# Overlapping both borders of a mixture layer: the batch before it and the attention behind it

### What is the reference?

```python
def reference(x, ctx_2048, mask, g_xattn, g_ffn, ...):        # x, ctx: 16 x 128 x 256, float32
    x = x + tanh(g_xattn[0]) * xattn0(layernorm(x), ctx_2048, mask)   # 16 heads of 8, channel-first
    x = x + tanh(g_ffn[0]) * mixture(layernorm(x))
    x = x + tanh(g_xattn[1]) * xattn1(layernorm(x), ctx_2048)         # 16 query, 4 key heads of 128
    x = x + tanh(g_ffn[1]) * bitlinear_ffn(layernorm(x))
    return x

def mixture(x):                                     # 2048 rows of 256, 8 experts, 2 for each row
    shared = (silu(x @ sh_gate_w.T) * (x @ sh_up_w.T)) @ sh_down_w    # 704 wide
    top_v, top_i = top_k(softmax(x @ router_weight.T), 2)
    combine = (one_hot(top_i, 8) * (top_v / top_v.sum(-1))[..., None]).sum(1)
    for e in range(8):                                                # 176 wide
        gate, up = split(x @ gate_up_proj[e].T)
        out += (silu(gate) * up @ down_proj[e].T) * combine[:, e:e + 1]
    return out + sigmoid(x @ shared_gate_w.T) * shared

def xattn1(x, ctx):
    q, k, v = rms_norm(x @ Wq, q_norm_w), rms_norm(ctx @ Wk, k_norm_w), ctx @ Wv
    return softmax(q @ k.T * 128 ** -0.5) @ v @ Wo                    # by heads

def weight_quant(w):                                # for the three weights of bitlinear_ffn
    scale = 1.0 / clip(mean(abs(w)), 1e-5)
    return round(clip(w * scale, -1, 1)) / scale
```

### What was edited?

At the first border, the last batch's way out (heads to DRAM and back, sums, factors, POOL's addition, statistics, normalisation) moves from the end of `attention0` into `mixture`, beside the transposes and logits of the other row blocks. The normalised rows of batches 0 to 14 are made inside `attention0`, twelve of them one batch ahead of its end, in the space that held its context. The router's constants, the first four weight pieces of the mixture and the split of the router come earlier too. The shared expert takes the four groups in the order 2, 3, 0, 1, and the last group turned is the one with the last batch.

The rounding of the last layer's weights leaves the first border: it is done in 12 pieces of 512 columns, one in each of the steps 2 to 13 of `attention1`, where each piece takes two passes of ACT and one of DVE.

At the second border, the block of the mixture ends without waiting for the last stores (POOL waits for them ahead of its gathers). The first context is loaded ahead, its key and value projections run before the gathered rows are there, and the projections of batch 0 use two more banks. Six pieces of the weights instead of four are loaded and split among the expert rows, and the other four are split after batch 0's queries.

```diff
-    c_all = sb("ctx", [P, B, D])
+    c_all = mix["xn"]
...
-            for b in range(-4, B + 3):
+            for b in range(-4, B + 1):
                 if ready(b - 2):
                     load_factor(b - 2)
-                if ready(b - 1):
+                if ready(b - 1) and b < B:
...
-            for j in range(M_STAGES):
-                sp.dma_start(shared["stage"][:, W_COLS * j:W_COLS * (j + 1)], shared["mix_dram"][j]).then_inc(shared["mix_staged"][j], 16)
+                if b == 2:
+                    for n in ("router", "upper", "rank", "tile_rank"):
+                        sp.dma_start(mix[n], mix[n + "_dram"]).then_inc(shared["mix_in"], 16)
+                j = b - (B - M_STAGES)
+                if 0 <= j < M_STAGES:
+                    sp.dma_start(shared["stage"][:, W_COLS * j:W_COLS * (j + 1)], shared["mix_dram"][j]).then_inc(shared["mix_staged"][j], 16)
...
-                nc.vector.bn_stats(shared["stats"][:, n, :], xres[:, n, :])
+                return nc.vector.bn_stats(shared["stats"][:, n, :], xres[:, n, :])
+
+            def aggregate_out(first, end):
+                for n in range(first, end):
+                    last = nc.vector.bn_aggr(mix["mv"][:, n, :], shared["stats"][:, n, :])
+                last.then_inc(s["aggr_done"], 1)
+
+            def normalise_out(first, end):
+                wait(dve, s["root_done"], 2 if end <= EARLY_ROWS else 4)
+                for n in range(first, end):
+                    nc.vector.tensor_scalar(mix["xn"][:, n, :], xres[:, n, :], mix["mv"][:, n, 0:1], mix["rstd"][:, n:n + 1],
+                                            ALU.subtract, ALU.mult)
+
+            def split_router():
+                wait(dve, shared["mix_in"], 64)
+                nc.vector.tensor_copy(mix["router_r"][:, :, 0, :], mix["router"]).then_inc(s["bit_chain"], 1)
...
-            def round_bit_weights(i):
-                w = bit_f[:, i, :]
-                if i == 2:
-                    wait(dve, s["bit_chain"], 3)
-                    nc.vector.tensor_scalar(w, w, bit_scale[:, i:i + 1], ROUND, ALU.mult, ALU.add).then_inc(s["bit_scaled"], 1)
-                wait(dve, s["bit_scaled"], i + 1)
-                nc.vector.tensor_scalar(w, w, ROUND + 1, ROUND - 1, ALU.min, ALU.max).then_inc(s["bit_chain"], 1)
-                if i == 2:
-                    wait(dve, s["bit_chain"], 6)
-                    nc.vector.tensor_scalar(shared["bit_w"][i][:], w, ROUND, None, ALU.subtract)
...
+                if b == B - 2:
+                    wait(dve, s["aggr_done"], 1)
+                    aggregate_out(0, EARLY_ROWS)
+                    split_router()
                 if b == B - 1:
-                    for i in range(3):
-                        round_bit_weights(i)
+                    normalise_out(0, EARLY_ROWS)
+                if b == B:
+                    wait(dve, s["aggr_done"], 3)
+                    aggregate_out(EARLY_ROWS, B - 1)
+                    normalise_out(EARLY_ROWS, B - 1)
...
-            for i in range(2):
-                round_bit_weights(i)
-            for i in range(2):
-                place_bit_weights(i)
...
+def early_weight(shared, part, j):
+
+    if j < 4:
+        return shared["early_" + part][:, 1024 * j:1024 * (j + 1)]
+    whole = shared["x_" + part + "1"] if j == 4 else shared["h_" + part]
+    return whole[:].rearrange("p k t -> p (k t)")
...
-    ORDER = 2, 3, 0, 1, 2, 3
+    shared["y_stored"] = y_stored
+    ORDER = 0, 1, 2, 3, 0, 1
+    SHARED_ORDER = 2, 3, 0, 1
...
+            uses = 16 * (B // 2)
+            sp.wait_ge(last_of["out_done_sem"], B)
+            sp.dma_start(last_of["out_dram"].rearrange("u p t -> p u t"), last_of["heads_out"][:]).then_inc(last_of["out_stored_sem"], 16)
+            sp.wait_ge(last_of["out_stored_sem"], uses)
+            src = last_of["out_dram"]
+            for name, rows in (("total", bass.AP(src.tensor, src.offset + HD0 * D, [[16 * D, HEADS0], [32, HD0], [1, 32]])),
+                               ("val", bass.AP(src.tensor, src.offset, [[16 * D, HEADS0], [D, HD0], [1, D]]))):
+                sp.dma_start(last_of[name][:], rows).then_inc(last_of[name + "_in_sem"], 16)
+            sp.wait_ge(s["last_chain"], 2)
+            sp.dma_start(last_of["factor_dram"], last_of["factor"][:]).then_inc(last_of["factor_stored_sem"], 16)
+            sp.wait_ge(last_of["factor_stored_sem"], uses)
+            src = last_of["factor_dram"]
+            sp.dma_start(last_of["spread"][:], bass.AP(src.tensor, src.offset, [[D, HEADS0], [0, HD0], [1, D]])).then_inc(last_of["spread_in_sem"], 16)
...
+                if i >= 13 and (i - 13) % 4 == 0 and i < 13 + 4 * EARLY:
+                    load_att(C_STAGES + (i - 13) // 4)
+                if i == ROW_TILES:
+                    sp.dma_start(shared["ctx0"][:], shared["ctx_dram"][0]).then_inc(shared["ctx_in0"], 16)
...
-            for b in range(B):
-                last = nc.vector.bn_aggr(mv[:, b, :], stats[:, b, :])
-            chain("row_means", last)
-            normalise(0)
-            normalise(1)
...
             split_weights(0)
+            dve.wait_ge(last_of["total_in_sem"], 16 * (B // 2))
+            nc.vector.reciprocal(last_of["inv"][:], last_of["total"][:]).then_inc(s["last_chain"], 1)
+            dve.wait_ge(s["last_chain"], 1)
+            nc.vector.scalar_tensor_tensor(last_of["factor"][:], last_of["inv"][:], gates[:, 0:1], last_of["mask_out"][:, B - 1, :],
+                                           ALU.mult, ALU.mult).then_inc(s["last_chain"], 1)
             split_low(2)
+            split_weights(1)
+            dve.wait_ge(s["last_chain"], 4)
+            nc.vector.bn_stats(stats[:, B - 1, :], xres[:, B - 1, :]).then_inc(s["last_chain"], 1)
+            dve.wait_ge(s["last_chain"], 5)
+            nc.vector.bn_aggr(mv[:, B - 1, :], stats[:, B - 1, :]).then_inc(s["last_chain"], 1)
+            dve.wait_ge(s["last_chain"], 8)
+            nc.vector.tensor_scalar(xn[:, B - 1, :], xres[:, B - 1, :], mv[:, B - 1, 0:1], rstd[:, B - 1:B],
+                                    ALU.subtract, ALU.mult).then_inc(s["xn_v"], 1)
             split_low(3)
...
+            one = slice(B - 1, B)
+            pool.wait_ge(last_of["val_in_sem"], 16 * (B // 2))
+            pool.wait_ge(last_of["spread_in_sem"], 16 * (B // 2))
             settle()
-            nc.gpsimd.tensor_scalar(rstd[:], mv[:, :, 1], LN_EPS, 1.0, ALU.add, ALU.mult).then_inc(s["xn_p"], 1)
-            pool.wait_ge(s["xn_p"], 1)
+            nc.gpsimd.tensor_tensor(last_of["weighed"][:], last_of["val"][:], last_of["spread"][:], ALU.mult).then_inc(s["last_chain"], 1)
+            pool.wait_ge(s["last_chain"], 3)
             settle()
-            nc.gpsimd.tensor_tensor(rstd[:], rstd[:], half_neg[:], ALU.pow).then_inc(s["rstd_done"], 1)
-            pool.wait_ge(s["rstd_done"], 2)
+            nc.gpsimd.tensor_tensor(xres[:, B - 1, :], xres[:, B - 1, :], last_of["weighed"][:], ALU.add).then_inc(s["last_chain"], 1)
+            pool.wait_ge(s["last_chain"], 6)
             settle()
-            for i in range(4):
-                b = TILES * ORDER[i] + 3
-                nc.gpsimd.tensor_scalar(xn[:, b, :], xres[:, b, :], mv[:, b, 0:1], rstd[:, b:b + 1],
-                                        ALU.subtract, ALU.mult).then_inc(s["xn_p"], 1)
-            pool.wait_ge(s["xn_p"], 5)
-            pool.wait_ge(s["xn_v"], 12)
+            nc.gpsimd.tensor_scalar(rstd[:, one], mv[:, one, 1], LN_EPS, 1.0, ALU.add, ALU.mult).then_inc(s["last_chain"], 1)
+            pool.wait_ge(s["last_chain"], 7)
+            settle()
+            nc.gpsimd.tensor_tensor(rstd[:, one], rstd[:, one], half_neg[:, one], ALU.pow).then_inc(s["last_chain"], 1)
+            pool.wait_ge(s["xn_v"], 1)
...
-EARLY = 4
+EARLY = 6
...
+            def load_bits(b):
+                wait(sp, s["bit_act"], 2 * b.number - 6)
+                sp.dma_start(bits[b.parity][:], shared["bit_dram"][b.plus(-2).number]).then_inc(bit_in[b.parity], 16)
...
-            step(fixed(-2), do_b=False, do_a=False)
-            step(fixed(-1), do_b=False, loading=True)
-            wait(pe, s["hi_w"], PIECES)
-            wait(pe, s["lo_w"], PIECES)
+            first = fixed(0)
+            wait(pe, s["ctx_in0"], 16)
+            turn_first(cbuf[0], 2, tr[0]).then_inc(s["ctx0"], 1)
+            project(first, 0)
+            project(first, 1)
+            transpose_k(first, False)
+            wait(pe, s["xn_done"], 1)
+            turn_first(xn, 0, tr[1]).then_inc(s["x_tr"], 1)
+            for c in range(2, 6):
+                project(first, c)
+            for i in range(2):
+                transpose_q(first, i)
+            transpose_in(fixed(1))
+            for i in range(2, 4):
+                transpose_q(first, i)
             step(fixed(0), before=False)
...
+            def clamp_bits(b):
+                wait(dve, s["bit_act"], 2 * b.number - 3)
```

(136 more changed lines are left out.)

279 lines of the change are left out of this document (140 added, 139 removed).

### What did one profiled run look like?

One profiled execution on the slowest core, in us unless ns is written; L12 is line 12 of the kernel. 1 busy time (PEld: TensorE's weight loads), 2 busy tenths in 40 slices (PEclk: granted clock), 3 DMA queues, 4 the chain that ended last, 5 costly groups with the idle time before them and its releaser, 6 DMA issues. The chain is left out here.

```text
span 1101.1 us, 20697 instructions
## 1 busy us (share of the span) xinstructions
PE 939.5 (85%) x6663; PEld 731.8 (66%) x6670; DVE 769.4 (70%) x1428; ACT 554.2 (50%) x1067; POOL 352.6 (32%) x487
## 2 busy tenths in 40 slices
PE   2799999986397988999458999999999999985775
PEld 1555555553386877999336888888888888873454
DVE  5788888862466433655347888888888888775886
ACT  1178887776133421566234544544444454443675
POOL 3002221111307500000333444444455444432771
PEclk9999999997578998999768999999999999997999
DMA  3344454421225420354220000000000000000001
GB/s 119 113 156 160 155 171 159 157 67 41 85 58 167 129 77 1 107 159 126 91 77 1 6 17 19 23 15 15 14 14 15 14 14 0 1 1 0 16 29 34
DMA packets 61484, 72.17 MB, mean 66 GB/s; under 512 B 10963, under 2 KB 51876, under 8 KB 61412
## 3 DMA queue, kind: packets, MB, share of 16 engines
q1 hardware_dynamic: 58340, 62.85, 17.9%
q0 software_dynamic: 3072, 8.39, 2.5%
HBM read 37.21 MB, written 21.10 MB: 53 GB/s over the span
## 5 line engine op out<-in xcount | busy, mean ns | idle before, releaser
L493 ACT ACTIVATE a_probs<-a_p 128x512 f32<-128x512 f32 x256 | 140.1, 595 | 56.2 <-PE a_p L301 54.1
L388 DVE TENSOR_REDUCE a_mx<-a_p 128x4 f32<-128x1024 f32 x128 | 153.1, 1218 | 14.7 <-PE a_p L279 14.6
L301 PE MATMUL a_p<-a_stack 32*128 32x256 f32 x512 | 92.7, 329 | 15.8 <-ACT a_probs L493 12.4
L301 PEld LDWEIGHTS a_p<-a_stack 32*128 32x128 f32 x512 | 60.6, 185 | 62.1 <-ACT a_probs L493 43.4
L1668 ACT ACTIVATE c_sq<-c_pj 128x512 f32<-128x512 f32 x80 | 47.8, 597 | 104.8 <-PE c_pj L1349 104.8
L1419 PE MATMUL c_out<-c_late_hi,c_o_hi 128*128 128x256 f32 x256 | 86.9, 340 | 1.7 <-DVE c_o_lo L1560 1.7
L1770 POOL TENSOR_TENSOR c_rms<-c_ms,c_half_neg 128x4 f32<-128x4 f32 x80 | 81.8, 1023 | 12.2 <-POOL c_ms L1767 0.4
L1796 POOL DMA_INDIRECT c_gathered<-results_dram,index x32 | 31.9, 998 | 163.7 <-DVE c_half_neg L1633 156.0
L1775 POOL TENSOR_TENSOR c_probs<-c_probs,c_inv 128x512 f32<-128x512 f32 x64 | 66.3, 1036 | 44.5 <-DVE c_inv L1555 44.5
L1767 POOL TENSOR_SCALAR c_ms<-c_ssq 128x4 f32<-128x4 f32 x80 | 16.3, 204 | 183.9 <-DVE c_ssq L1522 183.8
L279 PE MATMUL a_p<-a_stack 31*128 31x256 f32 x512 | 67.2, 346 | 6.9 <-DVE a_mx L388 4.1
(11 more groups left out here) (293 smaller groups left out, 2720.7 us busy)
## 6 DMA issues: line engine op xcount, KB each, us to landing
a_stack<-a_split SPq DMA_DIRECT2D x48, 256.0 KB
stage<-in_mix_w_dram SPq DMA_DIRECT2D x19, 384.0 KB, 3.3
stage<-in_att_w_dram SPq DMA_DIRECT2D x10, 512.0 KB, 3.6
rows_dram<-a_zeros SPq DMA_DIRECT2D x13, 384.0 KB, 4.0
m_xn<-rows_dram SPq DMA_DIRECT2D x39, 128.0 KB, 2.2
results_dram<-m_xn SPq DMA_DIRECT2D x39, 128.0 KB, 1.7
a_out_dram<-a_heads_out SPq DMA_DIRECT2D x16, 256.0 KB, 2.4
a_bit_f<-in_bit_w_dram SPq DMA_DIRECT2D x12, 256.0 KB, 3.6
```

Of the source, the lines that this page charges most:

```text
L301: last = nc.tensor.matmul(p2[k % 2][:, c * D:(c + 1) * D], stacks[n % SLOTS][rows, g, 1, c * P:(c + 1) * P], stacks[n % SLOTS][rows, g, 0, ...
L388: nc.vector.tensor_reduce(out, p1[pair][:].rearrange("p (i c s) -> p i c s", i=2, c=2), AX.X, ALU.max, negate=True).then_inc(s["max_done"], 1)
L493: nc.scalar.activation(probs[g % 2][:, j, :, :].rearrange("p c t -> p (c t)"), p2[k % 2][:], ACT.Exp).then_inc(s["exp_done"], 1)
```

### How fast was the old version?

| | |
|---|---|
| median of 3 runs | 1101.52 us (1099.51 to 1104.38) |
| the profiled execution's own time | 1102.94 us |
| its span in the trace | 1101.1 us |
| busy share PE, DVE, ACT, POOL | 85%, 70%, 50%, 32% |
| granted clock, mean | 0.944 |

### What was expected?

TensorE was taken to set the pace away from the borders (busy 98.45 of 100 us) and to idle at both borders behind chains of small dependent work. Sum: 1101.5 - 17 - 16 + 3 = 1071 us, range 1060 to 1084.

### What happened to the run time?

| | before | after |
|---|---|---|
| median (range) | 1101.99 us (1099.51 to 1104.38, 4 runs) | 1069.68 us (1066.90 to 1072.10, 4 runs) |
| the profiled execution's own time | 1102.94 us | 1072.10 us |
| its span in the trace | 1101.1 us | 1070.5 us |
| granted clock, mean | 0.944 | 0.951 |

What follows compares the result with a forecast made beforehand.

Steps and rivals of the forecast that it cites:

- First border: 17 us forecast: From attention to the shared expert: other blocks' work no longer waits behind the last batch's chain; 17 us gained.
- the reciprocal's place in the queue: First border, VectorE: the last batch's reciprocal waits behind the first two splits instead of the rounding, left at 276.51.
- From the reciprocal to the last group's turning: First border: weighing 4.55 us after the reciprocal, then some 4 us of small steps; last group turns near 285.
- The absolute time of the first product: End of the first border: the shared expert starts near 293.5 instead of 310.24.
- Second border: 16 us forecast: Start of the second attention: the first score's maximum comes near 566 instead of 582.91, counted as 16 us gained.
- the price of the norms: Second border: after combining near 537 and the projections, norms and transposes follow by about 557.
- combining began: Second border: combining still starts near 537, as gathers wait for the stores.
- the late split: Second border: four pieces still split after norms and transposes, the last loaded only then; about 9 us.
- the projections without pauses: Second border: four projections of about 2.6 us each run without pauses after combining.
- Given back: 3 us forecast: Outside the borders: rounding pieces in attention steps and two more weight splits among the rows cost 3 us.
- The charge for the rounding: Second attention's steps: 12 pieces, each two ScalarE passes and one VectorE, with little slack; part of the 3 us.
- The early weight splits: Among the expert rows: two more weight splits, charged within the 3 us given back.

### Why was the prediction right?

**The main cause.** The gain is idle time of TensorE at the two layer borders, filled with work that was ready. At the first border the time from the last copy of the attention's heads to the first product of the shared expert fell from 43.18 to 23.80 us (19.4 gained), at the second that from the last row result to the first addition of the second attention from 95.08 to 80.62 us (14.5 gained). TensorE was busy nearly as long as before in both (18.4 and 16.8 us, 60.6 and 60.4 us); its idle time fell by 17.7 and 14.3 us. Between the borders nothing moved: 218.89 and 218.65 us from the shared expert's first product to the last row result, 342.72 and 342.57 us for 13 attention steps.

**First border: 17 us forecast, 19.4 measured.** The mechanism was as forecast: the last batch's way out stays a chain, and the other blocks' turning, logits and splits go beside it. Put back ahead of the other rows, that way out made the border 32.36 us instead of 23.80, and the kernel took 1079.6 us: 8.6 of the 19.4 us are this overlap. Moving the rounding alone behind the reciprocal in VectorE's queue of the old kernel gave 2.9 us (1097.8 us). The remaining 7.9 us are by difference, and no run had them alone: normalising the other 15 blocks and splitting the router before the border, and the rounding being gone and not just behind the chain. That last matters, since the rounding, when it ran beside GpSimd's two operations of the chain, stretched them from 0.72 us each to 1.72 and 1.52.

There they ended 0.57 us after one VectorE pass (282.62, pass to 282.05) and 0.58 us after the next (284.29, pass to 283.71). In the Trainium skill, "SBUF — State Buffer", section "SBUF: two separate sides", VectorE and GpSimd share a port pair that certain VectorE instructions lock for their whole length, and GpSimd is then fully blocked. The trace agrees: of the 0.72 us that each takes alone, 0.57 and 0.58 lie behind the end of the pass, as if each had moved almost nothing until then.

The step that was off is the reciprocal's place in the queue. The forecast left it where it was, 9.45 us behind the heads' copy, because two splits now stood where the rounding had been; it came 6.9 us behind, and 5.2 with no split ahead. From the reciprocal to the last group's turning it took 8.45 us (forecast: about 8.5), and from there to the first product 8.45 us (forecast: 8.45). The absolute time of the first product, 293.6 us against 293.5 forecast, is exact only by luck, because the attention before it ended 2.8 us later in this execution.

What keeps the chain long, 15.4 us from the copy of the heads to the last group's turning, is its four trips through DRAM: from issue to the next link, storing the heads took 2.2 us, storing the factors 1.4 and loading them spread out 2.5 in the kernel after, and loading the sums 2.2 where nothing stood ahead of it on VectorE; together 8.3 us. The Trainium skill, "DMA: Bandwidth & Descriptors", section "Anatomy of one DMA — SWDGE (gpsimd) path", puts the fixed cost of a transfer on GpSimd's path at about 2.0 us. The four trips here are issued by SyncE and took 1.4 to 2.5 us each: three lie near that figure, and the store of the factors lies below it.

**Second border: 16 us forecast, 14.5 measured.** The forecast's own steps give 17 (582.91 - 566); its sum used 16. Here the price of the norms was too low. Combining to the end of the norms and transposes was forecast at 20 us and took 24.8 (519.38 to 544.19). The four projections of the queries did run close together, from 524.8 us until 532.8, but behind them VectorE went through the sums of squares one by one, with work of the next two batches between them: the squares for the last sum were ready at 536.03, but the sum began only at 539.49, behind a normalisation and the combination of batch 2 begun at 537.73, and each root on GpSimd then took 1 us more. The rest made up for part of it: combining began 7.1 us behind the last row result (forecast: 537 - 529.13 = 7.9), and the late split took 8.0 us, not 9.

With the old start of the second attention put back, this stage was 93.52 us and the kernel took 1081.3 us. So 12.9 us are the new order of the start: the context's projections ahead of the gathered rows, the two added banks, and the roots of the norms ahead of GpSimd's later gathers. No run parts these three. The forecast named only the projections without pauses; in the trace with the old start the root for the keys waited 4.8 us behind a deviation and gathers for later batches, and TensorE 6.2 us for the keys. The other parts at this border, six early weight pieces, the context loaded ahead and no wait for the stores at the end of the block, are worth 1.6 us together, once the first part is taken away; this border differed by 1.0 us between executions that share it, so the 1.6 is rough.

**Given back: 3 us forecast, nothing measured.** The charge for the rounding was wrong. A step takes 26.36 us with the rounding in it and 26.37 without, though each step got 1.95 us of passes on ScalarE and VectorE: TensorE is busy 49.2 of 50 us in both, and the passes fell into the others' slack. That slack was then used up: with every pass doubled a step took 26.67 us, 3.6 us more over the 13 steps, because the second VectorE pass held up a subtraction that TensorE waits for. The early weight splits cost nothing visible either, since the expert rows took as long as before (218.65 and 218.89 us). The stages outside the borders did give 3.2 us back, but in the first attention and the last layer, for which the sum has no term. That the sum, 1071, came within 1.3 us of the measured 1069.68 is therefore partly luck: the first border was forecast 2.4 us too low, the second 1.5 too high, and the 3 us given back were right in size and wrong in kind.

**Two stages that came out longer.** The attention before the first border was 2.8 us longer in after's profiled execution, and the last layer 2.4 us. The first is complete by the second batch, and from there on a batch takes 13.02 us in both. Part of it lies in a wait of TensorE for one load near the start (rows of before, then after):

```profile
66.48 0.39 PE L301 MATMUL a_p<-a_stack 32*128 32x256 f32 x2 [2.00 <-DMA a_stack<-a_top]
```

```profile
68.01 0.39 PE L311 MATMUL a_p<-a_stack 32*128 32x256 f32 x2 [3.04 <-DMA a_stack<-a_top]
```

In that stretch, 60 to 70 us, the granted clock was 0.93 against 1.00. The second lies at the end, with a lower clock (last 20 us; us, length, busy PE, PEld, DVE, ACT, POOL, clock, DMA share, GB/s):

```profile
1081.10:1101.10 20.00, 10.42 (x80) 7.90 (x80) 11.47 (x27) 8.46 (x12) 1.87 (x5) 0.97 0.12 40
```

```profile
1050.50:1070.50 20.00, 10.96 (x56) 8.18 (x56) 7.42 (x19) 5.85 (x9) 1.49 (x4) 0.62 0.10 33
```

The first does not look like a cost of the change. The end of the heads, 267.06 us before and 269.83 after, was 270.1, 270.8 and 276.2 us in three executions of kernels whose first attention is that of after, and 271.5 in one of the old kernel with its rounding moved, where 2.0 us were likewise lost by the second batch, at a granted clock of 0.86 from 60 to 70 us. That these are differences between executions is likely by this spread; it was not tried by itself.

The second goes with the changed kernels in most traces. The last 20 us had a clock of 0.62 in after and of 0.61 and 0.62 with the last batch put back and with the old start, and the last layer took 100.0, 101.6 and 100.8 us. In the two traces of kernels with the old borders the clock there was 0.97, and the layer took 97.6 and 97.8 us. With the passes doubled it was 0.86 and 97.1 us. In after the layer was 2.0 us ahead of before up to TensorE's last long wait, of 3.07 us in both; what came behind that wait took 14.5 us instead of 10.1, and in the last 10 us the granted clock was 0.50, the lower level of 1.2 GHz. So 2 to 4 us are lost there in three of four changed kernels, one execution of each. Why the clock fell in these and not in the others stays open.

### What carries over to other kernels?

At a layer border look for the chain of small steps that cannot be shortened (here heads out and back through DRAM, sums, factors, weighing, statistics, root), and ask which work of the next layer needs none of it; putting that work beside the chain gave 8.6 us at one border, and a new order of the start (ready products first, more banks, the roots ahead of later gathers) 12.9 at the other, while unblocking the head of the chain's queue gave 2.9 us. Look at each engine's own queue too: at the second border a root stood 4.8 us behind gathers for later batches. Work moved into a stage that one engine fills to 98% is free up to the slack of the others (1.95 us a step cost nothing), and doubling it once shows how much slack is left (0.31 us a step).

### What did the runs show of the hardware that was not expected?

The mean granted clock goes with the time of an execution: 13 executions of the kernel before took from 1099.5 us (clock 0.945) to 1108.8 (0.936), and four of after from 1066.9 (0.959) to 1072.1 (0.951). So one execution's stage is a sign of a change only beside that stage's own spread: the first attention ended between 267.1 and 276.2 us in six executions, while the first border of after took 23.7 to 23.8 us in three.

The clock also changed the price of a border's end: in the first border of after a logits product started every 0.11 us in the first set, at a granted clock of 1.00 (2.4 GHz), and every 0.21 us in the last two, at 0.50 (the lower level, 1.2 GHz). With the last batch put back the mixture was 3.8 us shorter than in after, at a granted clock of 1.00 instead of 0.87 in 40 us from about 20 us behind its first product; why it was granted there and not here stays open.
